# A pre-norm layer with attention and experts: fp32 transposes on TensorE replaced by in-place splits and DMA transposes

**Profile.** The page is one execution under the profiler, slowest core; times in us unless marked ns, Lnnn a source line. Parts: engine busy times, 40 slices in busy tenths (PEclk is TensorE's granted clock), DMA queues, the critical chain, the costliest instruction groups (busy, mean ns, idle before and its releaser), DMA issues.

```text
span 3791.1 us, 87113 instructions; the slowest of 8 cores (3785.4 to 3791.1 us)
## 1 busy us (share of the span) xinstructions
PE 3734.9 (99%) x35455; PEld 2084.6 (55%) x35664; DVE 2470.4 (65%) x3282; ACT 1479.4 (39%) x1759; POOL 0.2 (0%) x4
## 2 busy tenths in 40 slices
PE   8999999999999999999999999999999999999999
PEld 3444444445666666666676666554444444444444
DVE  5322222224888888888888888656676776676675
ACT  4111111114777777777777777212211111111110
POOL 0000000000000000000000000000000000000000
PEclk9999999999999999999999999999999999999999
DMA  6222222222111111111111101201122222232234
GB/s 201 68 72 78 71 63 73 81 64 54 33 30 30 33 36 36 40 36 36 36 36 33 30 11 50 90 7 41 62 89 89 78 89 89 78 98 82 85 97 139
DMA packets 227062, 241.24 MB, mean 64 GB/s; under 512 B 79960, under 2 KB 162008, under 8 KB 226672
## 3 DMA queue, kind: packets, MB, share of 16 engines
q1 hardware_dynamic: 226672, 235.66, 20.4%
HBM read 185.27 MB, written 50.33 MB: 62 GB/s over the span
## 4 chain that ended last, share of the span: by engine, by line
PE 98%; issue 1%; DVE 1%; ACT 0%; DMA 0%; DVEq 0%; SPq 0%; ACTq 0%
PE psS L557 18%; PE psP L470 12%; PE psP L471 12%; PE psP L469 11%; PE psO L580 10%; PE psG L470 7%; PE psG L469 7%; PE psG L471 7%; PE psO L589 7%; PE psO L586 2%; PE psO L584 2%; PE psT L481 1%; PE psS L598 0%; PE psX L644 0%; DMA xpro<-xin 0%
## 5 line engine op out<-in xcount | busy, mean ns | idle before, releaser
L1012 DVE TENSOR_TENSOR pl<-pb 128x1024 bf16<-128x1024 f32 x1024 | 1195.5, 1221 | 207.0 <-ACT pb L809 204.4
L809 ACT ACTIVATE pb<-psS,negs 128x1024 f32<-128x1024 f32 x1024 | 1080.2, 1115 | 341.9 <-PE psS L557 341.4
L589 PE MATMUL psO<-vb,pl 128*128 128x65 bf16 x8192 | 763.9, 193 | 0.0
L580 PE MATMUL psO<-vb,pb 128*128 128x129 bf16 x6144 | 744.2, 220 | 0.1
L557 PE MATMUL psS<-qb,kb 64*128 64x512 bf16 x6144 | 726.5, 378 | 1.6 <-ACT pb L809 1.3
L589 PEld LDWEIGHTS psO<-vb,pl 128*128 128x128 bf16 x8192 | 695.1, 97 | 2.4 <-issue 2.0
L1170 DVE SCALAR_TENSOR_TENSOR acc<-psP,s_all,acc 128x512 f32<-128x512 f32 x640 | 462.3, 748 | 322.1 <-PE psP L471 318.0
L580 PEld LDWEIGHTS psO<-vb,pb 128*128 128x128 bf16 x6144 | 560.5, 97 | 136.0 <-issue 136.0
L997 DVE TENSOR_TENSOR ost<-psG,ost 128x512 bf16<-128x512 f32 x160 | 110.6, 692 | 612.2 <-ACT ost L793 612.2
L878 ACT CAST wgh<-est 128x512 bf16<-128x512 f32 x224 | 137.0, 618 | 914.8 <-DVE est L1153 853.8
L557 PEld LDWEIGHTS psS<-qb,kb 64*128 64x128 bf16 x6144 | 270.3, 94 | 304.3 <-issue 13.9
(11 more groups left out here) (141 smaller groups left out, 3967.3 us busy)
## 6 DMA issues: line engine op xcount, KB each, us to landing
est<-we SPq DMA_DIRECT2D x384, 256.0 KB, 3.0
Kd<-ost SPq DMA_DIRECT2D x64, 256.0 KB, 2.6
Vd<-ost SPq DMA_DIRECT2D x64, 256.0 KB, 2.2
kb<-Kd SPq DMA_DIRECT2D x64, 256.0 KB, 3.0
vb<-Vd SPq DMA_DIRECT2D x64, 256.0 KB, 3.9
xst<-xin SPq DMA_DIRECT2D x28, 512.0 KB, 4.3
Qd<-ost SPq DMA_DIRECT2D x32, 256.0 KB, 2.6
qb<-Qd SPq DMA_DIRECT2D x32, 256.0 KB, 2.9
```

The lines of the kernel that those rows point to most:

```text
L580: e.matmul(psO[bank][:, col:col + 129], ph(b, s, t), v[:, o:o + 129], start=(c == 0 and col == 0), stop=False)
L589: r = e.matmul(psO[bank][:, hi:hi + 65], pl[b][:, i:i + 128], v[:, o + 64:o + 129], start=False, stop=(c == NCH - 1 and col == 387))
L809: a.activation(pb[n % NPB].bitcast(F32)[:, :], psS[place[n % NCH]][:, :], AF.Exp, bias=negs[:, 0:1], scale=0.125).then_inc(aE, 1)
L1012: v.tensor_tensor(pl[b][:, :], pb[b].bitcast(F32)[:, :], pb[b][:, 1:2048:2], ALU.subtract).then_inc(vP, 1)
```

**Timings so far.**

| | us |
|---|---|
| median of 3 runs | 3790.81 |
| the runs | 3789.44, 3790.81, 3852.76 |
| profiled execution, its own time | 3792.77 |
| its span, slowest core | 3791.1 |
| spans of the 8 cores | 3785.4 to 3791.1 |
| TensorE busy | 3734.9 (99%) |
| VectorE busy | 2470.4 (65%) |
| ScalarE busy | 1479.4 (39%) |

**Task.**

```python
x = L0_attn_query                                    # 4 x 4096 x 1024, fp32
x = x + attn(layernorm(x), Wq, Wk, Wv, Wp, bp)       # 16 heads of 64
x = x + ffn(layernorm(x), gate_w, gate_b, expert_w, expert_b)
# attn
q, k, v = x @ Wq / sqrt(64), x @ Wk, x @ Wv          # per head
out = softmax(q @ k.T) @ v                           # per head
return merge_heads(out) @ Wp + bp
# ffn: 8 experts
g = softmax(x @ gate_w + gate_b); w = g * (g >= 0.1); w = w / sum(w)
out = sum_e w[:, e] * (x @ expert_w[e] + expert_b[e])
```

**Change tried.** The fp32 transposes on TensorE go, but for the first four tiles. In their place ScalarE casts the normalised tile as it lies in SBUF to bf16, VectorE subtracts for the lower part, also in place, and SyncE issues DMA transposes of the two bf16 parts (128x1024 each) into the operand buffers. The finished attention output of a block is treated likewise (one transpose of 128x512, two of 128x256). Waits on the turned data become waits on the DMAs, some buffers move by 256 bytes to make room, and the weights of the first two expert products are loaded in smaller groups between the tiles' transposes. `side` spreads a tile over three steps instead of four.

```diff
@@ SyncE, first stage: called after the store of the step with phase == 2
+            def turn_tile(L, tb):
+                e.wait_ge(vLo, 2 * (L + 1))
+                if L % 4 == 0 and tb >= 1:
+                    e.wait_ge(tG, first_gen(tb))
+                for part_, buf in ((lnh, xth), (lnl, xtl)):
+                    e.dma_start(bass.AP(buf[(L // 4) % 2], (L % 4) * 128, [[DC * TB, 128], [TB, DC], [1, 128]]),
+                                part_[L % 2][:, :], transpose=True).then_inc(dT[L % 2], 16)
@@ SyncE, attention: called for the block before, behind the third prefetch of a block
+            def turn_out(B):
+                p, qb = divmod(B, NQB)
+                o = p * QH + qb * TB
+                e.wait_ge(vO, 2 * (B + 1))
+                e.dma_start(oh[:, o:o + TB].rearrange("p (t n) -> p t n", t=4), onh[:, :], transpose=True).then_inc(dOT, 16)
+                for i in range(2):
+                    e.dma_start(ol[:, o + i * 256:o + (i + 1) * 256].rearrange("p (t n) -> p t n", t=2),
+                                onl[i][:, :], transpose=True).then_inc(dOT, 16)
@@ SyncE, third stage
-            for k in range(2):
-                product_weights(k)
-            e.wait_ge(tPj, NT)
+            def turn_tile2(t):
+                e.wait_ge(vLo, 2 * (NLN + t + 1))
+                e.wait_ge(tPj, t + 1)
+                for part_, buf in ((l2h, xh2), (l2l, xl2)):
+                    e.dma_start(bass.AP(buf, t * 128, [[DC * QH, 128], [QH, DC], [1, 128]]),
+                                part_[t % 2][:, :], transpose=True).then_inc(dU[t % 2], 16)
+            for n in range(2):
+                chunk_weights(n)
+            for t in range(NT):
+                if t + 2 < 2 * HC:
+                    chunk_weights(t + 2)
+                turn_tile2(t)
+            for i in range(2):
+                e.wait_ge(dU[i], 16 * NT)
@@ TensorE
-                    e.wait_ge(vLo, 8 * (tb + 1))
+                    for i in range(2):
+                        e.wait_ge(dT[i], 64 * tb)
-                    L, phase = side(tb, j)
-                    if phase == 2:
-                        transposes(L)
-                    if i == TURN and B >= 1:
-                        turn(B - 1)
-            turn(NB - 1)
-                    e.wait_ge(vO, 2 * (NB - NQB + t // 4 + 1))
+                    e.wait_ge(dOT, 48 * (NB - NQB + t // 4 + 1))
             def gate(t):
-                e.wait_ge(vLo, 2 * (NLN + t + 1))
-                if t == 0:
-                    e.wait_ge(vO, 2 * NB)
+                e.wait_ge(dU[t % 2], 32 * (t // 2 + 1))
             for i in range(NT + 2):
                 if i < NT:
                     project_out(i)
                 else:
                     product_tile(0, i - NT)
-                if 1 <= i <= NT:
-                    transposes2(i - 1)
                 if i >= 2:
                     gate(i - 2)
@@ ScalarE and VectorE, first stage (the other two are alike)
+            def upper(L):
+                a.wait_ge(vLn, L + 1)
+                if L >= NFT + 2:
+                    a.wait_ge(dT[L % 2], 32 * ((L - NFT) // 2))
...
+                for h in range(2):
+                    o = slice(h * 512, (h + 1) * 512)
+                    a.copy(lnh[L % 2][:, o], lnx[L % 2][:, o]).then_inc(aHi, 1)
             def lower(L):
+                if L >= NFT + 2:
+                    v.wait_ge(dT[L % 2], 32 * ((L - NFT) // 2))
                 for h in range(2):
+                    o = slice(h * 512, (h + 1) * 512)
                     v.wait_ge(aHi, 2 * L + h + 1)
+                    v.tensor_tensor(lnl[L % 2][:, o], lnx[L % 2][:, o], lnh[L % 2][:, o],
+                                    ALU.subtract).then_inc(vLo, 1)
```

More of the change, by code:

```diff
@@ L90, in build_program @@
         vb = [at("vb%d" % i, 65 * K1 // 2 * i + 16 * K1, [128, NCH * 2 * VW], BF16) for i in range(2)]
-        qb_ = [at("qb%d" % i, 65 * K1 + 2 * K1 * i, [128, 2 * TB], BF16) for i in range(2)]
+        qb_ = [at("qb%d" % i, 64 * K1 + 768 + 2 * K1 * i, [128, 2 * TB], BF16) for i in range(2)]
         NPB = 5
-        pb = [at("pb%d" % i, 69 * K1 + 6 * K1 * i, [128, 2048], BF16) for i in range(NPB)]
-        pl = [at("pl%d" % i, 73 * K1 + 6 * K1 * i, [128, 1024], BF16) for i in range(NPB)]
+        pb = [at("pb%d" % i, 68 * K1 + 768 + 6 * K1 * i, [128, 2048], BF16) for i in range(NPB)]
+        pl = [at("pl%d" % i, 72 * K1 + 768 + 6 * K1 * i, [128, 1024], BF16) for i in range(NPB)]
         EW = 3 * 129 + 65
-        ev = at("ev", 99 * K1, [128, 2 * EW])
+        ev = at("ev", 98 * K1 + 768, [128, 2 * EW])
         onr = at("onr", 200 * K1, [128, TB])
+        onh = at("onh", 102 * K1 + 320, [128, TB], BF16)
+        onl = [at("onl0", 103 * K1 + 320, [128, TB // 2], BF16), at("onl1", 200 * K1, [128, TB // 2], BF16)]
         wpst = at("wpst", 202 * K1, [128, TB])
@@ L115, in build_program @@
         lnx = [at("lnx%d" % i, 176 * K1 + 4 * K1 * i, [128, D]) for i in range(2)]
+        lnh = [at("lnh%d" % i, o * K1, [128, D], BF16) for i, o in enumerate((102, 184))]
+        lnl = [at("lnl%d" % i, o * K1, [128, D], BF16) for i, o in enumerate((202, 186))]
         xpro = [at("xpro%d" % i, 4 * K1 * i, [128, D]) for i in range(4)]
@@ L133, in build_program @@
         ln2 = [at("ln2%d" % i, 92 * K1 + 4 * K1 * i, [128, D]) for i in range(2)]
+        l2h = [at("l2h%d" % i, 100 * K1 + 2 * K1 * i, [128, D], BF16) for i in range(2)]
+        l2l = [at("l2l%d" % i, 200 * K1 + 2 * K1 * i, [128, D], BF16) for i in range(2)]
         be32 = at("be32", 100 * K1, [128, D])
@@ L152, in build_program @@
             psS = [psum(e1, "psS%d" % i, 1024) for i in range(2)] + [psS2]
-            psR = psS2
         with ExitStack() as e1:
@@ L162, in sm @@
             return es.enter_context(nc.semaphore(name))
-        tTr, tG, tS, tP, tB, tPj, tGm, tSt, tBe, tY, tC = (
-            sm(n) for n in ("tTr", "tG", "tS", "tP", "tB", "tPj", "tGm", "tSt", "tBe", "tY", "tC"))
+        tTr, tG, tS, tP, tPj, tGm, tSt, tBe, tY, tC = (
+            sm(n) for n in ("tTr", "tG", "tS", "tP", "tPj", "tGm", "tSt", "tBe", "tY", "tC"))
         aRs, aHi, aW, aG, aE, aV, aO, aWp, aGe, aSc, aEw, aBp, aBe, aC = (
@@ L174, in build_program @@
         dXp = [sm("dXp%d" % i) for i in range(4)]
+        dOT = sm("dOT")
+        dU = [sm("dU%d" % i) for i in range(2)]
+        dT = [sm("dT%d" % i) for i in range(2)]
         dX = [sm("dX%d" % i) for i in range(2)]
@@ L198, in side @@
         def side(tb, j):
-            i = j - 8 if tb == 0 else j
-            return (4 * (tb + 1) + i // 4, i % 4) if tb + 1 < NTB and 0 <= i < 16 else (None, None)
+            t, phase = divmod(j - 8 if tb == 0 else j, 3)
+            return (4 * (tb + 1) + t, phase) if tb + 1 < NTB and 0 <= t < 4 else (None, None)
         def weight_chunks(tb, j):
@@ L225, in xt_half @@
             return bass.AP(buf[(L // 4) % 2], h * 4 * TB + (L % 4) * 128, [[DC * TB, 128], [TB, 4], [1, 128]])
-        def x2_half(buf, t, h):
-            return bass.AP(buf, h * 4 * QH + t * 128, [[DC * QH, 128], [QH, 4], [1, 128]])
+        NFT = 4
         def out_parts(g, kind):
@@ L254, in build_program @@
         BATCH = (3, 3, 3, 3, 2, 3, 3, 3, 3, 3, 3)
-        TURN = 4
         start = [sum(BATCH[:i]) for i in range(len(BATCH))]
@@ L365, in sync_prog @@
                     L, phase = side(tb, j)
-                    if phase == 2 and L + 1 < NLN:
+                    if phase == 1 and L + 1 < NLN:
                         x_tile(L + 1)
@@ L380, in sync_prog @@
                                     o[:, :].rearrange("p (z n) -> p z n", z=2)).then_inc(dS[g % NOST], 16)
+                    if phase == 2:
+                        turn_tile(L, tb)
                     if tb > 0 and j == 8:
@@ L416, in sync_prog @@
                         e.dma_start(wpst[:, :], wp[c * 128:(c + 1) * 128, h * TB:(h + 1) * TB]).then_inc(dWp, 16)
+                    if i == 2 and B >= 1:
+                        turn_out(B - 1)
                 if B + 2 < NB:
@@ L426, in sync_prog @@
                 res_tile(t)
+            turn_out(NB - 1)
             e.wait_ge(tP, NS)
@@ L450, in y_quarter, with chunk_weights @@
                                 acc[:, g * D + h * TB:g * D + (h + 1) * TB]).then_inc(dO, 16)
-            for k in range(2):
-                product_weights(k)
-            e.wait_ge(tPj, NT)
+            def chunk_weights(n):
+                for r in RAW_OF[n]:
+                    weight_block(r)
+            def turn_tile2(t):
[12 more added lines that the diff above has]
+                e.wait_ge(dU[i], 16 * NT)
             for r in (0, 32, 64):
@@ L541, in scores @@
                     e.wait_ge(vG, NG)
-                if B >= 1 and c == start[TURN + 1] + 2:
-                    e.wait_ge(vO, 2 * B)
                 if c == 0:
@@ L591, in values @@
                 r.then_inc(tP, 1)
[L593 to L599, removed]
             for B in range(NB):
@@ L632, in project_out, with tile_turned @@
```

(87 more changed lines are left out.)

**Forecast.** The prediction took TensorE, busy 99% of the span, to bound all three stages. From 3790.8 us it took off 64 us for transposes and waits and added 6 us for gate waits: 3733 us, range 3710 to 3800.

**Outcome.** The edit saved 1.3% of the run time.

The changed kernel takes 3740.29 and 3741.40 us where the kernel before takes 3789.44 and 3790.81; the ratio is 0.987, 95% interval 0.983 to 0.991, some 49 us less. The profiled execution took 3740.29 us, with spans of 3734.0 to 3738.5 us.

A forecast was written before the change was run, and what follows sets the result against it.

The forecast's parts named there:

- TensorE bounds all stages, so its transposes come off the end: All three stages: TensorE is busy 99% of the span, so removing its fp32 transposes and two waits gains 64 us.
- the chain's 0.58: Attention: four fp32 transposes on TensorE cost 0.58 us in the chain, counted 32 times among the transposes removed.
- A DMA transpose of 256 KB takes some microseconds, and two of them about 8: Output projection: both 256 KB transposes take about 8 us where some 6 remain; elsewhere a long lead hides them.
- The strongest case against: A 256 KB transpose takes 15 us, stretching first stage and projection; kernel near 3900 us; slower by over 2% given 0.14.
- The gates wait about 1 us in each of 16 tiles, 6 us net: Output projection: gates wait about 1 us in each of 16 tiles for the DMA transposes; 6 us subtracted from the gain.
- the short lead that the forecast named: Output projection: tiles follow in 11.8 us, the split is done some 5 us into projection t+2, some 6 us remain.

**Why the prediction was right.**

The kernel got 49 us faster (3790.1 to 3740.8 us, 1.3%) because its bound, TensorE, lost 480 fp32 transposes from its stream and, by a denser schedule that came with the change, four short waits in the first stage. Against that stand two new waits in the output projection, 15.6 us behind loads that were issued late and 7.5 us near its end. The forecast was 3733 us, within 2% of before, with a range up to 3800; the time lies in it, 8 us above the point. That it lies so near is luck in part. By stage the forecast comes to gains of some 24, 22 and 10 us (first stage, attention, output projection; 1 us more is rounding), and measured were 41, 19 and a loss of 9: 17 us that it did not count offset most of the 19 us by which it missed the last.

- **TensorE bounds all stages, so its transposes come off the end.** This held. In the first stage 28 tiles gave 24.0 us, measured between two kernels that share the schedule and differ in who turns the tiles: 0.86 us for a tile's eight transposes, where the chain of waits of the kernel before had 0.87 and busy times would have said 32 us in all. In attention the stage got 19.0 us shorter. Without the wait of 3.4 us that went too, that is 15.6 us or 0.49 us for each of 32 blocks; the forecast took the chain's 0.58 and came to 22 us with the wait. The chain's piece fitted in the first stage and was a fifth too large here.
- **The wait before each new block of the first stage.** The forecast left this term out: only the transposes were counted as removed, though the change also finishes a tile in three steps instead of four. With that schedule alone, and every transpose on TensorE, the kernel took 3776 us instead of 3793: the first stage shrank by 17.4 us, 11.5 of it four waits of 2.9 us and some 5 TensorE's clock, which read 0.66 to 0.68 in the 5 us behind three of them.
- **A DMA transpose of 256 KB takes some microseconds, and two of them about 8.** The direction was right and the size pessimistic: each landed in 2.8 us, and the pair was there 4.1 us after the first issue (1.27 us to the second issue, 2.83 to its landing). The Trainium skill ("Advanced Engine Details and Errata", X-Bar Transpose (TRN2)) says that transposing DMAs are as fast as regular ones; in time to landing the trace agrees, 2.8 to 2.9 us against 2.9 us for a plain transfer of 256 KB. The strongest case against, 15 us each, did not occur.
- **The gates wait about 1 us in each of 16 tiles, 6 us net.** This step failed, in place and in size. Its own sum does not close: 16 tiles at 1 us are 16 us, and nothing gives the 6. Most gates did not wait. The first waited 15.6 us, the second to last 7.5, one more 0.5.
- **The first gate's wait is no property of the transposes of its tile.** SyncE issues in order, and at the end of attention the change puts the last block's transposes, with the split that they wait for, ahead of the bias row, the residual tiles and the expert weights, while TensorE starts the next stage at once. Against that start the loads went out some 13 us later than before. The weights landed 16.1 us after their issue, behind 4 MB of residual tiles (before, behind the same tiles, up to 14.7), VectorE stood 8.7 us for them, and the split of the first tile stood behind it. With the bias row and the first weights issued first, the wait fell to 0.7 us, the stage from 209.5 to 192.9 us and the kernel to 3724 us. With the stage's turning put back on TensorE instead, the weights came as late, TensorE waited 8.9 us, and nothing was won: 3741 us.
- **The wait of 7.5 us comes of the short lead that the forecast named.** The forecast took the split of a tile to be done some 5 us into the projection two tiles on, with 6 us left for the transposes. Measured near the end of the stage, the split was done and the first transpose issued 6.1 us behind the projection before, and the pair was there at 10.5 us; a gate and a projection, some 11 us together, cover that. Behind the last projection only a gate and 12 matmuls cover it, and the second to last gate waits. The wait stayed at 7.5 us when the loads went out first.

In sum, from core 1 of before to the slowest core of after: 24 us of first-stage transposes, 17 of schedule and clock, 19 in attention, minus 9 in the output projection and 3 of scatter between cores in the start of the first projection, 48 us.

**What to carry to other kernels.**

Where a full engine does work that idle queues can do, price it by its pieces in the chain, then read the diff for the schedule changes that come with it: here they were worth 17 us, against 24 of the first stage's transposes. When one queue issues everything in order, a new DMA that waits for an engine's result delays all behind it, here the bias row by some 9 us; look at what the next stage needs first, and put that ahead of it and of bulk loads that have a lead. And look at the end of a loop for work that was hidden by an iteration that no longer comes: 7.5 us here. The Trainium skill ("VectorE: DVE Perf Modes", Rules for kernel authors) advises TensorE for a 128x128 transpose whose result may lie in PSUM. By latency this case agrees: eight took 0.87 us on TensorE, and the two DMA transposes in their place 4.1 us. But TensorE was the bound, the turned data of the first stage had time to spare, and moving them off TensorE saved 24 us there.

**What the runs showed of the hardware.**

A wait of only 2.9 us on TensorE can cost more than itself: behind three of four such waits the granted clock read 0.66 to 0.68 over 5 us, with matmuls at the lower of the two levels (1.2 instead of 2.4 GHz) in part of them, and behind the fourth it stayed at 1.00; which of the four it was differed between two cores of one execution. Taking the four out was worth 17.4 us, not 11.5.

A weight block of 256 KB that lands in 2.9 us as a rule took 16.1 us when it was issued right behind eight tiles of 512 KB, and none took over 8.3 us when the first ones went ahead of them.

A DMA transpose occupied SyncE's queue for about 1.2 us per issue, against some 0.3 to 0.8 for plain ones, and added no wait on TensorE in the first two stages, where the turned data had a lead. A transposed byte cost the DMA engines more than a plain one: the hardware queue moved 267.14 MB in 25.1% of the 16 engines' span, and 235.66 MB in 20.4% before. By an estimate from these figures and the spans, the 31.5 MB more took 5.2 us per MB where all transfers of the kernel before took 3.3.
